# Second graph layer: edge scalars transposed on VectorE, one-hot operands held in PSUM

**Profiler page.** The page is one execution under the profiler, slowest core; times in us unless marked ns, Lnnn a source line. Parts: engine busy times, 40 slices in busy tenths (PEclk is TensorE's granted clock), DMA queues, the critical chain, the costliest instruction groups (busy, mean ns, idle before and its releaser), DMA issues. The chain is left out here.

```text
span 7029.8 us, 115671 instructions
## 1 busy us (share of the span) xinstructions
PE 4746.0 (68%) x33893; PEld 3537.5 (50%) x33893; DVE 3921.0 (56%) x6917; ACT 1188.6 (17%) x3364; POOL 3069.5 (44%) x3249
## 2 busy tenths in 40 slices
PE   3777777777777776888765565656666666656666
PEld 2555555555555555777544444444444444444444
DVE  7877777777787655666444333433334433333434
ACT  1222222222222221000210111111111111111111
POOL 0566565655565562000145444444444444444442
PEclk7877777777777778999777667666666666666666
DMA  3333333333333335777222111111111111111111
GB/s 131 94 91 96 96 97 96 96 92 97 96 97 97 96 94 150 219 217 218 73 77 50 44 45 44 44 44 45 44 45 44 46 44 46 45 45 44 44 44 32
DMA packets 602395, 572.30 MB, mean 81 GB/s; under 512 B 183060, under 2 KB 491412, under 8 KB 602308
## 3 DMA queue, kind: packets, MB, share of 16 engines
q0 software_dynamic: 150528, 258.71, 13.4%
q1 hardware_dynamic: 414772, 227.28, 13.3%
q10 hardware_dynamic: 37008, 85.28, 4.0%
HBM read 412.44 MB, written 158.52 MB: 81 GB/s over the span
## 5 line engine op out<-in xcount | busy, mean ns | idle before, releaser
L2293 POOL DMA_INDIRECT q_fg<-f,q_index x1568 | 1502.8, 958 | 1872.5 <-DVE q_prod L2336 1388.1
L1026 POOL DMA_INDIRECT messages<-stage,place x1568 | 1511.4, 964 | 1032.0 <-ACT stage L1237 541.8
L2525 PE MATMUL q_ps_m<-q_prod,q_onehot_sh 128*32 128x160 f32 x12544 | 875.9, 433 | 1064.1 <-DVE q_sums L2350 966.7
L2350 DVE SCALAR_TENSOR_TENSOR q_sums<-q_ps_m,split_q,q_sums 128x161 f32 x784 | 301.0, 384 | 1932.6 <-remote 1707.7
L1328 PEld LDWEIGHTS ps_m<-by_attr,turned 128*128 128x128 f32 x6272 | 1107.9, 228 | 305.1 <-issue 266.1
L1328 PE MATMUL ps_m<-by_attr,turned 128*128 128x160 f32 x6272 | 1217.2, 355 | 33.8 <-issue 26.9
L2525 PEld LDWEIGHTS q_ps_m<-q_prod,q_onehot_sh 128*32 128x32 f32 x12544 | 516.8, 154 | 1366.0 <-DVE q_sums L2350 984.6
L1298 PE MATMUL ps_y<-w_xy,xt 32*128 32x256 f32 (+3 forms) x1176 | 493.6, 726 | 495.7 <-ACT xz L1209 262.7
L2512 PE MATMUL q_ps_w<-q_wfc,q_hidden 64*128 64x192 f32 x3136 | 564.5, 435 | 171.0 <-issue 79.4
L1237 ACT COPY stage<-ps_m 128x320 f32<-128x320 f32 x784 | 336.6, 434 | 1792.6 <-PE ps_m L1328 1000.9
L1490 PE MATMUL ps_g<-rows_in,local 128*128 128x161 f32 x3328 | 547.9, 314 | 108.2 <-DVE local L1450 100.2
(11 more groups left out here) (245 smaller groups left out, 4462.6 us busy)
## 6 DMA issues: line engine op xcount, KB each, us to landing
nat<-in_edge_attr SPq DMA_DIRECT2D x392, 256.0 KB
rows_in<-messages ACTq DMA_DIRECT2D x208, 324.0 KB, 3.4
rows_in<-messages SPq DMA_DIRECT2D x208, 324.0 KB, 3.4
messages<-stage,place POOLq DMA_INDIRECT x1568
q_fg<-f,q_index POOLq DMA_INDIRECT x1568
messages<-zeros ACTq DMA_DIRECT2D x49, 324.0 KB, 2.2
q_a<-in_edge_attr SPq DMA_DIRECT2D x196, 64.0 KB
xw<-in_x SPq DMA_DIRECT2D x98, 80.0 KB
```

The costliest lines, as they stand in the source:

```text
L1026: nc.gpsimd.indirect_dma_start(out=msgs, out_offset=bass.IndirectOffsetOnAxis(ap=place[:, r, k:k + 1], axis=0), in_=stage[:, r, k, :], in_ ...
L2293: nc.gpsimd.indirect_dma_start(out=fg[:, i, v, :], out_offset=None, in_=f_tab, in_offset=bass.IndirectOffsetOnAxis(ap=index[:, i // 2, i % ...
L2525: nc.tensor.matmul(ps_m[strip, 0:D0], oh_sh[:, strip], prod[:, h % 2, g * QUAD + v, 1 if c < 3 else 0, :], start=(v == 0), stop=(c < 3 and ...
```

**Starting point.**

| | us |
|---|---|
| time before, median of 3 executions (7005.57 to 7010.68) | 7006.61 |
| the profiled execution's own time | 7031.52 |
| its span in the trace | 7029.8 |
| TensorE matmul busy in the span | 4746.0 (68%) |
| VectorE busy | 3921.0 (56%) |
| GpSimd busy | 3069.5 (44%) |
| ScalarE busy | 1188.6 (17%) |

**Computes.**

```python
h = jax.nn.silu(edge_scalars @ (Wfc1 / jnp.sqrt(jnp.float32(FC_IN))))     # 16 -> 64
w = h @ (Wfc2 / jnp.sqrt(jnp.float32(FC_H)))                              # 64 -> 192
w0, w1, w2, w3 = w[:, :64], w[:, 64:128], w[:, 128:160], w[:, 160:192]
e0, e1 = f0[edge_src], f1[edge_src]                                       # gathered rows of 160
sh0, sh1 = edge_attr_sh[:, :1], edge_attr_sh[:, 1:4]
mid0 = w0 * e0 * sh0
mid1 = w3 * jnp.einsum('eum,em->eu', e1, sh1) / jnp.sqrt(3.0)
mid2 = w1[:, :, None] * e0[:, :, None] * sh1[:, None, :]
mid3 = w2[:, :, None] * e1 * sh0[:, :, None]
# segment mean of each over edge_dst, a linear map and gate per node, residual, layer norm
```

**Patch.** VectorE transposes a batch's 128 x 128 edge scalars itself, straight from SBUF to SBUF, two batches ahead of their use, in front of message 0; it works in 32 x 32 blocks, so the layout of the first weight matrix, of the SiLU's views and of the order of the gathered slices is adapted. TensorE's transpose and ScalarE's copy go, and with them one PSUM bank. A new PSUM bank `ps_a` holds the numbers 0 to 31, written once, and the edge attributes of the current batch, copied there by a new VectorE instruction between the two one-hot instructions. `onehot` and `onehot_sh` read one operand each from that bank.

```diff
@@ -2162,7 +2162,7 @@
...
             MORE = P - NV - 1
-            wfc1 = sb("wfc1", [P, PAIRS, P])
+            wfc1 = sb("wfc1", [P, 4, P])
             wfc2 = sb("wfc2", [P, 192])
@@ -2176,7 +2176,7 @@
...
             onehot_sh = sb("onehot_sh", [P, AHEAD, BATCH, 4, 32])
-            scal_t = sb("scal_t", [P, P])
+            scal_t = sb("scal_t", [P, 2, P])
             hidden = sb("hidden", [P, 2, PAIRS, P])
@@ -2191,22 +2191,27 @@
...
             x2 = sb("x2", [P, D0])
-            ps_t = ps("ps_t", [P, 512])
-            ps_h = ps("ps_h", [P, PAIRS, P])
+            ps_h = ps("ps_h", [P, 4, P])
             ps_w = ps("ps_w", [P, 2, 2, 2, 256])
             ps_m = ps("ps_m", [P, 512])
+            ps_a = ps("ps_a", [P, 512])
             ps_f = ps("ps_f", [P, 512])
             s_zero, s_w, s_prep, s_scaled, s_cnt, s_clean = (sem(n) for n in ("zero", "w", "prep", "scaled", "cnt", "clean"))
+            s_harm, s_numbers = sem("harm"), sem("numbers")
             s_a16 = [sem(f"a16_{h}") for h in range(AHEAD)]
...
             s_index, s_hot, s_oh = sem("index"), sem("hot"), sem("oh")
-            s_t, s_scal_t, s_h, s_hid, s_wt = (sem(n) for n in ("t", "scal_t", "h", "hid", "wt"))
+            s_scal_t, s_h, s_hid, s_wt = (sem(n) for n in ("scal_t", "h", "hid", "wt"))
             s_msg, s_m, s_add = sem("msg"), sem("m"), sem("add")
...
             WEIGHTS = 16 * (10 + 15 + 3)
+            numbers, harmonics = ps_a[:, 0:32], ps_a[:, 32:32 + 4 * BATCH]
+
+            def place_of(v):
+                return v % 2 * 2 + v // 2
 
@@ -2220,7 +2225,7 @@
...
                         k = t * AHEAD + h
-                        reached(sp, s_t, k - AHEAD + 1)
+                        reached(sp, s_scal_t, k - AHEAD + 1)
                         sp.dma_start(a16[:, h, :, :], of16[:, bass.ds(k * 2, 2), :]).then_inc(s_a16[h], 16)
@@ -2241,7 +2246,7 @@
...
                     for v in range(BATCH):
-                        sp.dma_start(wfc1[16 * v:16 * v + 16, v // 4 * 2 + v % 2, v // 2 % 2 * 64:v // 2 % 2 * 64 + 64], A["Wfc1"]).then_inc(s_w, 16)
+                        sp.dma_start(wfc1[16 * v:16 * v + 16, v // 2, v % 2 * 64:v % 2 * 64 + 64], A["Wfc1"]).then_inc(s_w, 16)
                     for v in range(2):
@@ -2290,7 +2295,7 @@
...
                         for v in range(QUAD):
-                            nc.gpsimd.indirect_dma_start(out=fg[:, i, v, :], out_offset=None, in_=f_tab,
+                            nc.gpsimd.indirect_dma_start(out=fg[:, i, place_of(v), :], out_offset=None, in_=f_tab,
                                                          in_offset=bass.IndirectOffsetOnAxis(ap=index[:, i // 2, i % 2 * QUAD + v:i % 2 * QUAD + v + 1], axis=0)).then_inc(s_fg[i], 16)
@@ -2314,14 +2319,23 @@
...
                         oh = onehot[:, h, :, :]
-                        nc.vector.tensor_tensor(oh, iota[:, 0:32].unsqueeze(1).broadcast_to([P, BATCH, 32]),
+                        nc.vector.tensor_tensor(oh, numbers.unsqueeze(1).broadcast_to([P, BATCH, 32]),
                                                 dst_q[:, bass.ds(k * 2, 2), :].rearrange("p j v -> p (j v)").unsqueeze(2).broadcast_to([P, BATCH, 32]),
...
                         dve.wait_ge(s_a4[h], (t + 1) * 16)
+                        reached(dve, s_oh, k)
+                        nc.vector.tensor_copy(harmonics, a4[:, h, :, :].rearrange("p g w -> p (g w)")).then_inc(s_harm, 1)
+                        dve.wait_ge(s_harm, k + 1)
                         nc.vector.tensor_tensor(onehot_sh[:, h, :, :, :], oh.unsqueeze(2).broadcast_to([P, BATCH, 4, 32]),
-                                                a4[:, h, :, :].rearrange("p g (v c) -> p (g v) c", c=4).unsqueeze(3).broadcast_to([P, BATCH, 4, 32]),
+                                                harmonics.rearrange("p (v c) -> p v c", c=4).unsqueeze(3).broadcast_to([P, BATCH, 4, 32]),
                                                 ALU.mult).then_inc(s_oh, 1)
+
+                    def scalars(t, h):
+                        k = t * AHEAD + h
+                        reached(dve, s_h, k - 1)
+                        dve.wait_ge(s_a16[h], (t + 1) * 16)
+                        nc.vector.transpose(scal_t[:, h % 2, :], a16[:, h, :, :].rearrange("p g w -> p (g w)")).then_inc(s_scal_t, 1)
 
@@ -2384,6 +2398,8 @@
...
                             k = t * AHEAD + h
+                            if not (last and h >= AHEAD - 2):
+                                scalars(t + (h + 2) // AHEAD, (h + 2) % AHEAD)
                             message(t, h, 0)
@@ -2398,6 +2414,10 @@
...
 
+                    nc.vector.tensor_copy(numbers, iota[:, 0:32]).then_inc(s_numbers, 1)
+                    scalars(0, 0)
+                    scalars(0, 1)
+                    dve.wait_ge(s_numbers, 1)
                     onehots(0, 0)
@@ -2417,15 +2437,11 @@
...
                 def _(act):
-                    def transposed(k):
-                        reached(act, s_h, k)
-                        act.wait_ge(s_t, k + 1)
-                        nc.scalar.copy(scal_t[:, :], ps_t[:, 0:P]).then_inc(s_scal_t, 1)
-
                     def silu(k, par):
...
                         act.wait_ge(s_h, k + 1)
-                        nc.scalar.activation(hidden[:, par, :, :], ps_h[:, :, :], ACT.Silu, scale=0.25).then_inc(s_hid, 1)
+                        nc.scalar.activation(hidden[:, par, :, :].rearrange("p b (a e) -> p b a e", a=4),
+                                             ps_h[:, :, :].rearrange("p a (b e) -> p b a e", b=PAIRS), ACT.Silu, scale=0.25).then_inc(s_hid, 1)
 
@@ -2462,8 +2478,6 @@
...
                                 silu(k + 1, (h + 1) % 2)
-                            if not last or h < AHEAD - 2:
-                                transposed(k + 2)
                             if not last:
@@ -2472,9 +2486,7 @@
...
                     act.wait_ge(s_w, WEIGHTS)
-                    transposed(0)
                     silu(0, 0)
-                    transposed(1)
                     iteration(0)
@@ -2490,17 +2502,11 @@
...
                 def _(pe):
-                    def transposed(t, h):
-                        k = t * AHEAD + h
-                        pe.wait_ge(s_a16[h], (t + 1) * 16)
-                        reached(pe, s_scal_t, k)
-                        nc.tensor.transpose(ps_t[:, 0:P], a16[:, h, :, :].rearrange("p g w -> p (g w)"), ident[:, :]).then_inc(s_t, 1)
-
-                    def hidden_layer(k):
+                    def hidden_layer(k, par):
                         reached(pe, s_hid, k)
                         pe.wait_ge(s_scal_t, k + 1)
-                        for j in range(PAIRS):
-                            last = nc.tensor.matmul(ps_h[:, j, :], wfc1[:, j, :], scal_t[:, :], start=(j == 0), stop=(j == PAIRS - 1))
+                        for a in range(4):
+                            last = nc.tensor.matmul(ps_h[:, a, :], wfc1[:, a, :], scal_t[:, par, :], start=(a == 0), stop=(a == 3))
                         last.then_inc(s_h, 1)
@@ -2522,7 +2528,7 @@
...
                                 strip = slice(32 * c, 32 * c + 32)
-                                nc.tensor.matmul(ps_m[strip, 0:D0], oh_sh[:, strip], prod[:, h % 2, g * QUAD + v, 1 if c < 3 else 0, :],
+                                nc.tensor.matmul(ps_m[strip, 0:D0], oh_sh[:, strip], prod[:, h % 2, g * QUAD + place_of(v), 1 if c < 3 else 0, :],
                                                  start=(v == 0), stop=(c < 3 and v == QUAD - 1), tile_position=(0, 32 * c))
@@ -2556,9 +2562,7 @@
...
                             if not last or h < AHEAD - 1:
-                                hidden_layer(k + 1)
-                            if not last or h < AHEAD - 2:
-                                transposed(t + (h + 2) // AHEAD, (h + 2) % AHEAD)
+                                hidden_layer(k + 1, (h + 1) % 2)
                             edge_weights(k, h % 2, 1)
@@ -2572,9 +2576,7 @@
...
                     pe.wait_ge(s_clean, 1)
-                    transposed(0, 0)
-                    hidden_layer(0)
-                    transposed(0, 1)
+                    hidden_layer(0, 0)
                     iteration(0)
```

**Effect.** The edit hardly moved the run time (+0.42%).

| | us |
|---|---|
| kernel before, median of 8 executions (6998.72 to 7010.68) | 7006.09 |
| changed kernel, median of 8 executions (7019.53 to 7045.47) | 7035.46 |
| changed over before | 1.0042 (95% interval 1.0031 to 1.0053) |
| the changed kernel's profiled execution, its own time beside its span | 7045.32, 7043.6 |

The change costs 29 us, 0.42%. Of the page after, part 2, the busy tenths in 40 slices that were shown of before: VectorE (DVE) is busier in the second layer, TensorE (PE) a little less, and no engine is near full.

A forecast was written before the change was run, and what follows sets the result against it. No engine is full; a round of waits in the second layer's loop sets the pace. Transpose 0.3 plus copy 0.3 us a batch, 196 batches, give 118 us, taken as 100 us for hiding: 7105 us, between 6980 and 7150 us.

The forecast's parts named there:

- The change adds 0.6 us a batch.: Second layer, VectorE before message 0 ends: transpose 0.3 us plus copy and wait 0.3 us, 196 batches, 118 us.
- VectorE resumes about 2 us after the last gather; I take that as it stands.: Second layer's loop: VectorE resumes about 2 us after GpSimd's last gather, after 9.91 us of idleness; taken as given, unexplained.
- What is removed pays nothing.: TensorE's transpose and ScalarE's copy aren't between the last gather and message 0, so dropping them saves nothing.
- The prediction's clause on the other side: Dropped transpose and PSUM operands shorten VectorE's 9.91 us idleness by perhaps 1 us a batch: 6930 us; faster, chance 0.22.
- The one-hots stay as they are.: `onehot` (0.42 us) and `onehot_sh` (1.23 us) on VectorE run no faster with one operand read from PSUM.
- The gathers as a link of the round: Second layer's round: VectorE resumes about 2 us after the last gather; message 0's end frees the next gather's ring slot.

**Why the prediction was wrong in size and right in direction.**

The forecast was 7105 us, some 100 us slower, in a range of 6980 to 7150 us. The measured outcome is 29 us slower: 7006.09 us before, 7035.46 us changed. The direction and the place held; of the size less than a third came. The main cause of the loss is that the change puts a transpose and a copy on VectorE between the first add and the end of message 0, a stretch that GpSimd's next gathers wait for. The traces give it 5.10 us before and 5.44 us changed, 66 us over 191 batches. With spare instructions of nearly the same length there, and nothing else changed, the kernel took 7063.25 us against 7017.36 us, 46 us more. With the two new instructions moved to where VectorE waits anyway, the changed kernel took 7030.71 us, 14 us more than before on its chip: half of the loss is left, and what makes it is open.

- **"The change adds 0.6 us a batch."** Too large; 0.35 us measured. The copy was put at 0.3 us with the wait behind it. It takes 195 ns and lengthened the way from one one-hot to the other by 0.18 us (0.50 to 0.68 us, means over 191 batches). The transpose was put at 0.3 us and takes 306 ns, as it was sized, but added only 0.17 us: 0.19 us in front of message 0, which got 0.02 us shorter. A mean duration isn't what an instruction adds to a chain; the distance between two starts is. By this alone the forecast would have been some 69 us slower, so this isn't the step that decides.
- **"VectorE resumes about 2 us after the last gather; I take that as it stands."** This is the step that failed. The way from GpSimd's first gather of a batch to VectorE's first add isn't a constant: it fell from 11.10 to 10.88 us with the change (11.13 to 10.95 us in the first pair of traces), and 34 to 41 us of the 66 came back. With the spare VectorE work alone it fell to 10.94 us, 30 us over the batches, so most of the return comes of the longer stretch itself. Over the traces of the slower chips it broadly falls as VectorE's stretch grows: 11.26 us at 5.04, 11.10 and 11.13 at 5.10, 11.01 and 10.91 at 5.22, 10.95 and 10.88 at 5.44, 10.94 at 5.46. With the two instructions moved to where VectorE waits, the stretch was 0.40 us shorter than in the changed kernel and this way 0.31 us longer, so the kernel still took 7030.71 us, 1.0019 of before. The mean moves because the early resumptions get more frequent: in two traces of one chip the first add comes 0.3 to 1.8 us after the last gather in 66 of 191 batches of the changed kernel and in 37 of before, and earlier than that in 44 against 31.
- **"What is removed pays nothing."** Probably wrong, by a comparison on one chip: 25 us for the whole change against 46 us for the VectorE work alone, so some 21 us come of the rest, though the two intervals overlap a little. The prediction's clause on the other side had named this, at 1 us a batch; 0.1 us is what it was. TensorE's length doesn't make it: the kernel with VectorE's transpose alone took 7021.28 us, and 7003.88 us with a spare transpose put back on TensorE.
- **"The one-hots stay as they are."** Right for their own time: 1226 ns before, 1221 ns changed, and 418 ns both. But the operands in PSUM pay on GpSimd, which the prediction has no term for: gathers that start inside a one-hot took up to 1.99 us before, 10 to 16 us too much in an execution, and none took over 0.97 us with the change. The Trainium skill, SBUF — State Buffer, Who interferes with whom, has it that a VectorE instruction with both inputs in SBUF contends with GpSimd's reads; the traces agree: the gather is the one that waits, and ends 0.82 us after the one-hot's end.
- **The gathers as a link of the round.** Right: with half of them left out the changed kernel took 6078.68 us in one execution, 938 us less than the kernel before on that chip, with the same VectorE and TensorE work. The prediction took from the rows that VectorE resumes after the last gather, and couldn't say why; the traces show that TensorE's updates come late then, and not why either.

What sets the early resumptions stays open. TensorE's end within the burst goes with them: in the first trace of the kernel before, in rounds whose eight gathers run without a break, those with an early add (0.3 to 1.8 us after the last gather) have TensorE's last matmul ended 4.97 to 6.24 us after the burst's first gather, those with a late one 6.11 us or more. In the changed kernel the two overlap: late ones begin at 4.98 us there. TensorE's granted clock goes with them too: in the batches in which it rises within the burst, it rises to the full one of its two levels (2.4 GHz, from 1.2) at a median of 3.8 us after the first gather in before, 3.4 us in the changed kernel and 3.0 us with spare VectorE work, in the three traces of one chip. A longer stretch on VectorE delays the burst against TensorE's work that started with the add. That is argued from these numbers; no run set the clock or the order of updates by itself.

**What to carry to other kernels.**

In a loop where several engines wait for each other in turn, first cut the round at its marks and take the mean of every part over all batches, and don't hold the waits constant: here, of 0.35 us that was added to one part, 0.2 us left another. Price an added instruction by the distance between starts, over all batches: one round's rows said 0.13 us for the copy, and the mean is 0.18 us. Before work is moved off an engine in such a loop, put spare work of the same length on the engine that will take it: that run gives the cost apart from the gain, on the same chip. And look at the neighbour's rows when an operand moves: the one-hots took the same time from PSUM, and it was the gathers beside them that got shorter.

**What the runs showed of the hardware.**

- A gather that starts while VectorE runs an instruction with both inputs in SBUF is held up. In the seven traces whose one-hots read SBUF alone, 14 to 33 gathers of each took over 1 us instead of 0.95 us, nearly all of them ending 0.82 us after the one-hot's end; in the three traces with eight gathers a batch whose one-hots read one operand from PSUM, none did. VectorE's instruction isn't slower for it: 1230 ns beside gathers, 1225 ns without.
- TensorE's semaphore updates reach VectorE and ScalarE late while GpSimd issues indirect gathers. In the round of the changed kernel shown above, three updates of matmuls that ended by the records from 5025.10 to 5027.5 us are recorded at 5032.65, 5033.46 and 5033.55 us, after the last gather's end at 5031.65 us. Over that kernel's traces the hidden layer's update comes a median of 7.0 to 7.1 us after the recorded end, 1.8 us after the last gather's end. The edge weights' update, where it ends less than 2 us into the burst, comes at once (median 0.02 us), and so do VectorE's own updates in the same bursts (0.01 us).
- More work on VectorE made the kernel faster: with four spare transposes a batch (and a spare copy) 6722.80 us, with one 6759.38 us, on the same chip.
- Chips differ: the kernel before took 7006.09, 7016.40 and 7017.36 us in three comparisons and 6715.42 us in a fourth. With the same kernel, the one with one spare transpose, the first gather to the first add takes 9.58 us on the last chip and 10.94 us on another; gathers are 1.25 us apart on all of them.
